# An MoE and BitNet kernel on one core: expert results weighted when they are evicted and added to a token table in DRAM, instead of stored and gathered by token

## The chip, the cores and the metric

The kernel runs on one core of a Trainium2 chip. The metric is the device time of one execution in microseconds (us), as a median of several runs. The core has TensorE (PE in the profile, and PEld for its weight loads), VectorE (DVE), ScalarE (ACT), GpSimd (POOL) and SyncE (SP, which here only issues DMAs). Every indirect DMA, one whose rows are picked by a list of indices, is issued by POOL. Work on different engines is ordered by semaphores alone: an engine waits until a semaphore has reached a count.

## The reference

The input x is [2, 1024, 256] in float32, so there are 2048 tokens of width 256. Four steps follow one another:

```python
h = x + relu(x @ w_down[b]) @ w_up[b]              # adapter, weights scaled by the condition
logits = h @ Wg                                     # 8 experts, each token takes its best two
w1, w2 = gate1 / (gate1 + gate2), gate2 / (gate1 + gate2)
xe[expert, place] += h                              # each expert has room for C = 1024 tokens
ye = gelu(xe @ W1 + b1) @ W2 + b2                   # per expert, 256 -> 1024 -> 256
x2 = x + ye[idx1, pos1] * (w1 * keep1) + ye[idx2, pos2] * (w2 * keep2)
y = x2 @ weight(cond) + bias(cond)                  # a linear layer of rank 30 made from the condition
out = x2 + bitlinear(silu(depthwise_conv(bitlinear(y))))
```

Here `keep` is 0 for a token that found no room, and bitlinear quantises its input per token and its weights to three values.

## The kernel before

The program is written by hand for each engine: five functions, one for each engine, in which instructions stand in the order of issue. Nothing reorders them. It runs in four stages.

**Token stage.** There are 16 tiles of 128 tokens. For each tile PE makes the adapter's output (L1320), DVE adds x (`h_tok`, L955), PE transposes it (L1329), ACT copies the transpose out (`evac_h`, L671) and cuts a high half in float16 (`h_cut`, L672), POOL makes the low half (L573), and PE makes the logits (L1335). SP stores the halves into the DRAM table `h_rows` (L472), one row of 1 KB for each token. When all tiles are done ACT cuts the first expert's weights into halves and scales them (L675, L697, four pieces), and POOL makes their low halves (L578, four pieces).

**Routing.** DVE finds the two best experts of each token (L964 to L976), PE counts places (L1369 to L1378), and DVE turns places into slots (L979 to L991) and one-hot tables (L1001 to L1005), from which PE makes for each slot the token that fills it (`slot_token`, L1016). DVE then plans the experts' turns (`plan`) and after that computes the tokens' two shares (L1067 to L1073). POOL gathers tile 0 (`gather`, L586 and L589). It waits for `u_in`, the end of a chain of small DMAs that SP has queued (L480, L484), before it enters its loop.

**Expert stage.** An expert has up to 8 tiles of 128 slots. Only experts that have tokens take a turn. Tiles alternate between two sets of buffers (v = 0, 1). For one tile POOL copies the slot's tokens (L586) and gathers their rows (L589), PE transposes them (`turn_tile`, L1405), DVE copies them out (L1061), PE makes the hidden layer with 48 matmuls (L1434), ACT applies gelu (L736), DVE cuts halves (L1089, L1091), PE makes the result with 24 matmuls (L1450), and DVE evicts it with b2 added (L1100). PE's order is hidden(T), turn_tile(T+1), result(T), hidden(T+1). SP stores each result into `y_rows`, by slot (L518), and fills the slots of experts without tokens (L498).

**Second half.** When all results are stored, POOL gathers for each of eight steps (a step is two tiles of tokens) the two results of each token, four indirect DMAs a step (L625). DVE weights and adds them (`combine`, L1134 and L1143), which gives x2 in `x_sb`. A step then goes through a chain: PE transposes x2 (`turn_x2`, L1466), ACT copies (`evac_x2`, L774), PE projects down (L1475), ACT adds the bias (L781), PE projects up (L1484), DVE finds the scales (L1149 to L1153), ACT rounds (L789), DVE quantises (L1171 to L1180), PE transposes (L1494), ACT copies (L795). In the same stretch ACT and DVE make the three-valued weights (L1120 to L1125, L754, L756) and PE and ACT transpose them (L1570, L764). Convolution, silu and the last matmuls follow.

```python
def front(k):                       # PE's part of step k
    if k < STEPS: project_down(k)
    if k + 1 < STEPS: turn_x2(k + 1)
    if k < STEPS: project_up(k)     # waits for tokens_rounded of step k - 1
    if k >= 2: turn_xq(k - 2)
```

## Time and profile before

| what | value |
|---|---|
| median of 3 runs | 443.22 us (440.8 to 444.65) |
| the profiled execution's own time | 441.27 us |
| its span, first to last instruction | 439.8 us |
| granted TensorE clock, mean | 0.856 |
| busy share PE, DVE, ACT, POOL | 78%, 66%, 51%, 26% |
| expert tiles in this input | 32, and four experts have none (4 fills of 1024 KB, `y_rows<-x_sb`) |

The 32 tiles are four experts with eight tiles each. The span leaves 1.47 us of the profiled execution's time outside. Busy shares are averages over stages with different limits, so they say little here. A row of the time line reads: start and duration in us, engine, line and operation, output and inputs, count, and in brackets the idle time before it and who ended that.

### The profile page before, as it was taken

The page shows a single profiled execution, that of the slowest core. Times are in us where ns is not written, and L with a number is a line of the kernel's source. Part 1 is how long each engine was busy: PE and PEld are TensorE (multiplying, and loading weights), DVE is VectorE, ACT ScalarE, POOL GpSimd, SP SyncE. Part 2 cuts the span into 40 slices and gives each one's busy share as a digit, 9 for nine tenths or more (in the row PEclk, how much of TensorE's full clock was granted, in tenths as well). Part 3 has the DMA queues.
Part 4 walks back from the last instruction along what each step waited for, and adds up shares of the span by engine and source line. Part 5 has one row for each costly group of instructions (what it writes and reads, how often), then busy time and mean ns, then how long its engine had stood idle before and what let it go on. Part 6 is the DMA issues. An engine that isn't in the chain of part 4 may idle for free.

```text
span 439.8 us, 10485 instructions
## 1 busy us (share of the span) xinstructions
PE 343.0 (78%) x3231; PEld 263.2 (60%) x3232; DVE 288.8 (66%) x664; ACT 222.4 (51%) x452; POOL 112.6 (26%) x145
## 2 busy tenths in 40 slices
PE   4999965179999999999999999318688672757473
PEld 4366751168988998889988999314353330424352
DVE  2321179946874577656775556544987699779977
ACT  3242374325653455446543444423474798697262
POOL 1033262131122222212222220277750000441100
PEclk9985556569999999999999999855796998698598
DMA  7961113334441444141115210123320000012105
GB/s 215 412 225 50 48 51 109 105 133 146 143 143 55 149 143 132 47 143 48 48 48 187 94 40 24 37 83 104 101 83 1 0 1 0 1 48 72 50 23 191
DMA packets 31000, 41.06 MB, mean 93 GB/s; under 512 B 6086, under 2 KB 26502, under 8 KB 30854
## 3 DMA queue, kind: packets, MB, share of 16 engines
q1 hardware_dynamic: 26758, 30.34, 20.6%
q0 software_dynamic: 4224, 10.49, 7.8%
q8 instruction: 9, 0.15, 0.1%
q14 instruction: 9, 0.07, 0.1%
HBM read 26.08 MB, written 12.64 MB: 88 GB/s over the span
## 4 chain that ended last, share of the span: by engine, by line
PE 57%; DVE 19%; issue 8%; POOL 7%; ACT 3%; DMA 3%; SPq 1%; POOLq 0%; DVEq 0%; ACTq 0%
PE ps L1434 19%; PE ps L1450 19%; POOL w_area L625 7%; DVE peak L1210 3%; PE ps L1320 3%; DVE early L1229 3%; PE ps L1335 2%; PE ps L1329 2%; PE ps L1517 2%; PE ps L1312 2%; DVE early L1200 2%; PE ps L1405 2%; DVE wdec L1200 1%; DVE x_sb L1237 1%; PE ps L1301 1%
## 5 line engine op out<-in xcount | busy, mean ns | idle before, releaser
L736 ACT ACTIVATE early<-ps,b_now 128x128 f32<-128x128 f32 x256 | 80.0, 363 | 101.1 <-PE ps L1434 96.9
L1434 PE MATMUL ps<-early,w_area 128*128 128x128 f16 x1536 | 93.1, 222 | 5.7 <-issue 4.9
L1434 PEld LDWEIGHTS ps<-early,w_area 128*128 128x128 f16 x1536 | 89.2, 99 | 10.5 <-issue 9.2
L1450 PE MATMUL ps<-w_area,early 128*128 128x256 f16 x768 | 90.1, 273 | 0.1
L1450 PEld LDWEIGHTS ps<-w_area,early 128*128 128x128 f16 x768 | 73.0, 98 | 10.1 <-DVE early L1091 1.8
L1091 DVE TENSOR_TENSOR early<-early 128x256 f16<-128x256 f32 x128 | 54.6, 426 | 4.4
L1089 DVE CAST early<-early 128x256 f16<-128x256 f32 x128 | 37.2, 291 | 26.7 <-ACT early L736 25.9
L1517 PE MATMUL ps<-h_tok,w1qT 128*128 128x512 f16 x128 | 33.1, 411 | 19.8 <-DVE early L1202 13.7
L625 POOL DMA_INDIRECT w_area<-y_rows,slot x32 | 34.4, 1075 | 30.4 <-POOLq L618 20.9
L586 POOL COPY token_now<-slot_token 128x1 int32 (+1 forms) x32 | 9.5, 296 | 125.4 <-PE ps L1405 107.3
L589 POOL DMA_INDIRECT early<-h_rows,token_now x32 | 33.2, 1037 | 24.3 <-POOL token_now L586 24.3
L1100 DVE SCALAR_TENSOR_TENSOR early<-ps,b_now 128x256 f32<-128x256 f32 x32 | 13.6, 424 | 34.0 <-PE ps L1450 34.0
L1517 PEld LDWEIGHTS ps<-h_tok,w1qT 128*128 128x128 f16 x128 | 12.5, 103 | 37.2 <-issue 24.6
L955 DVE TENSOR_TENSOR h_tok<-ps,x_sb 128x256 f32<-128x256 f32 x16 | 6.8, 424 | 27.4 <-PE ps L1320 27.4
L573 POOL TENSOR_TENSOR h_cut<-h_tok,h_cut 128x256 f16<-128x256 f32 x16 | 10.7, 669 | 43.0 <-ACT h_cut L672 43.0
L1229 DVE TENSOR_TENSOR early<-w_area,route 128x1024 int8<-128x1024 f32 x16 | 18.8, 1217 | 2.4 <-ACT route L857 2.4
L634 POOL TENSOR_TENSOR w_area<-w_area,wdec 128x1023 f32<-128x1023 f32 x2 | 5.2, 2578 | 51.0 <-ACT wdec L827 51.0
L1405 PE MATMUL ps<-ident,early 128*128 128x128 f16 x128 | 12.6, 222 | 7.2 <-issue 6.6
L1466 PE MATMUL ps<-ident,x_sb 128*128 128x128 f32 x32 | 7.4, 372 | 13.2 <-DVE x_sb L1143 13.2
L1484 PE MATMUL ps<-v_sb,wdec 30*128 30x256 f32 x32 | 10.9, 467 | 8.1 <-ACT wdec L781 8.1
L675 ACT ACTIVATE w_area<-w_area 128x1024 f16<-128x1024 f32 x16 | 16.8, 1052 | 0.0
L671 ACT ACTIVATE hT<-ps 128x256 f32<-128x256 f32 x16 | 6.1, 383 | 20.8 <-PE ps L1329 20.8
(220 smaller groups left out, 537.0 us busy)
## 6 DMA issues: line engine op xcount, KB each, us to landing
w_area<-in_L_ffn_W_dram SPq DMA_DIRECT2D x8, 1024.0 KB, 5.3
y_rows<-early SPq DMA_DIRECT2D x32, 128.0 KB, 1.7
y_rows<-x_sb SPq DMA_DIRECT2D x4, 1024.0 KB
wdec<-in_L_cond_W_dec_dram SPq DMA_DIRECT2D x1, 3855.0 KB, 17.1
x_sb<-in_x_dram SPq DMA_DIRECT2D x4, 512.0 KB, 5.3
h_rows<-h_cut SPq DMA_DIRECT2D x4, 512.0 KB, 2.9
wdec<-in_L_ffn_w_dram SPq DMA_DIRECT2D x2, 1024.0 KB, 6.8
h_cut<-early POOLq DMA_DIRECT2D x8, 256.0 KB, 2.2
```

Of the source, the lines that this page charges most:

```text
L589: pool.indirect_dma_start(out=xg[v], out_offset=None, in_=h_rows, in_offset=bass.IndirectOffsetOnAxis(ap=token_now[:, v:v + 1].bitcast(U32 ...
L625: pool.indirect_dma_start(out=yg[:, s % RING, t, c, :], out_offset=None, in_=y_rows, in_offset=bass.IndirectOffsetOnAxis(ap=slot[:, c, PAI ...
L675: act.activation(w_hi[u][:, bass.ds(step * CK, CK)], raw[u][:, bass.ds(step * CK, CK)], ACT.Copy, scale=W_SCALE).then_inc(w_high_cut, 1)
L736: ins = act.activation(g32[v][:, f * P:(f + 1) * P], hidden(f), ACT.Gelu, bias=b1_now[:, u, f:f + 1], scale=1.0 / W_SCALE)
L1089: dve.tensor_copy(g_hi[v][:, a:z], g32[v][:, a:z]).then_inc(g_high_cut[v], 1)
L1091: dve.tensor_tensor(g_lo[v][:, a:z], g32[v][:, a:z], g_hi[v][:, a:z], ALU.subtract).then_inc(g_low_cut[v], 1)
L1100: dve.scalar_tensor_tensor(out=y_sb[v], in0=ps[:, 4 + v, 0:D], scalar=1.0 / W_SCALE, in1=b2_now[:, u, :], op0=ALU.mult, op1=ALU.add).then_ ...
L1229: dve.tensor_tensor(q8[b][:, f, :], gact[b][:, f, :], scale_row[:, :], ALU.mult).then_inc(chunk_int8, 1)
L1405: ins = pe.transpose(dst[:, m * P:(m + 1) * P], xg[v][:, m * P:(m + 1) * P], ident16[:, :])
L1434: ins = pe.matmul(dst, w[u][:, c * F + f * P:c * F + (f + 1) * P], xgT[v][:, (part_x * DC + c) * P:(part_x * DC + c + 1) * P], start=(m == ...
L1450: ins = pe.matmul(ps[:, 4 + v, 0:D], g[v][:, f * P:(f + 1) * P], w[u][:, WN + f * D:WN + (f + 1) * D], start=(f == 0 and m == 0), stop=(f ...
L1517: ins = pe.matmul(unit_banks(n)[:, half * BLK:(half + 1) * BLK], w1qT[:, m % DC, f * P:(f + 1) * P], xqT[:, m, t:t + BLK], start=(m == 0), ...
```

## The change

Four things change together.

1. `y_rows`, its 32 stores, its fills, the 32 gathers and `combine` are gone. In their place stands `x2_rows`, a DRAM table with a row for each token, which SP fills with x in the token stage (2 MB, and 512 KB of spare rows for empty slots). When a result is evicted, DVE scales it by the share of each of its rows, and POOL adds the tile to its tokens' rows by an indirect DMA with an addition (`add_result`). Before that POOL keeps the tile's row numbers (`save_row`), since the gather of the next tile overwrites them. Each addition waits until the addition before it has landed. In the end SP loads x2 back, in eight DMAs of 256 KB.
2. A row of `h_rows` is wider: 272 words instead of 256. The last 16 are the token's shares for the eight experts, and the same divided by 256. DVE makes them right after its choice of experts, ahead of the slots, and SP stores them as 2048 pieces of 64 bytes behind the stores of x. The table's rows are in another order (partition first). ACT takes the share of the tile's expert out of the gathered row ahead of gelu, and multiplies b2 by it behind gelu.
3. The cuts of the first expert's weights move into the token stage, behind tiles 6, 9, 12 and 14 (`FIRST_CUTS`).
4. PE transposes tile 0 before it waits for the plan.

```diff
@@ token stage, POOL
+                if i in FIRST_CUTS:
+                    step = FIRST_CUTS.index(i)
+                    pool.wait_ge(w_scaled, step + 1)
+                    part_of = slice(step * CK, (step + 1) * CK)
+                    pool.tensor_tensor(w_lo[0][:, part_of], raw[0][:, part_of], w_hi[0][:, part_of], ALU.subtract).then_inc(w_low_cut, 1)
@@ token stage, SP
+            sp.dma_start(x2_rows[T:T + 4 * P, :].rearrange("(p i) d -> p i d", p=P), x_sb[:, 0:4, :]).then_inc(x_rows_out, 16)
+            sp.dma_start(x2_by_tile, x_sb[:, :, :]).then_inc(x_rows_out, 16)
+            sp.dma_start(h_rows[T:T + P, D:ROW], x_sb[:, 0, 0:2 * E]).then_inc(shares_out, 16)
+            sp.wait_ge(shares_made, 2)
+            sp.dma_start(h_by_tile[:, :, D:ROW], shares.rearrange("p i s e -> p i (s e)")).then_inc(shares_out, 16)
@@ POOL, the new functions
+            def save_row(v, m):
+                pool.wait_ge(result_added[v], pool.snap(16 * m + 16))
+                pool.wait_ge(weight_picked[v], m)
+                pool.sem_inc(row_free, 1)
+                pool.tensor_copy(row_of_result[:, v:v + 1], row_now[:, v:v + 1]).then_inc(row_saved[v], 1)
+                pool.wait_ge(row_saved[v], m)
+            def add_result(v, m, others_added):
+                pool.wait_ge(result_done[v], pool.snap(m + 1))
+                pool.wait_ge(result_added[1 - v], others_added)
+                pool.sem_inc(rows_free, 1)
+                pool.wait_ge(x_rows_out, 32)
+                pool.indirect_dma_start(out=x2_rows, out_offset=bass.IndirectOffsetOnAxis(ap=row_of_result[:, v:v + 1].bitcast(U32), axis=0),
+                                        in_=y_sb[v], in_offset=None, compute_op=ALU.add).then_inc(result_added[v], 16)
@@ expert loop, ACT
+                                    act.wait_ge(rows_gathered[v], 16 * m + 16)
+                                    act.wait_ge(result_done[v], m + 1)
+                                    act.activation(weight_now[:, v, :].unsqueeze(2), shares_now[v][:, :, bass.ds(e, 1)], ACT.Copy).then_inc(weight_picked[v], 1)
...
+                                    act.activation(b2_weighted[v], b2_now[:, u, :], ACT.Copy, scale=weight_now[:, v, 1:2]).then_inc(b2_weighted_done[v], 1)
@@ expert loop, DVE
-                                    dve.wait_ge(result_out[v], m * 16 + 16)
+                                    dve.wait_ge(result_added[v], m * 16 + 32)
-                                    dve.scalar_tensor_tensor(out=y_sb[v], in0=ps[:, 4 + v, 0:D], scalar=1.0 / W_SCALE, in1=b2_now[:, u, :],
+                                    dve.scalar_tensor_tensor(out=y_sb[v], in0=ps[:, 4 + v, 0:D], scalar=weight_now[:, v, 0:1], in1=b2_weighted[v],
@@ after the experts, SP
+            sp.wait_ge(results_all_added, 1)
+            for s in range(STEPS):
+                sp.dma_start(x_sb[:, PAIR * s:PAIR * (s + 1), :], x2_by_tile[:, PAIR * s:PAIR * (s + 1), :]).then_inc(x2_in[s], 16)
```

In POOL's expert loop, one tile of buffer set 0 was a copy and a gather; the rows before are:

```order
L606 COMPARE_AND_BRANCH
L607 REGISTER_ALU
L607 COMPARE_AND_BRANCH
L585 REGISTER_ALU [waits h_rows_out,table_done]
L585 ISA
L586 ISA [waits rows_turned0]
L586 COPY token_now<-slot_token 128x1
L589 DMA early<-h_rows,token_now 128x512 [waits tile_tokens0,h_rows_out]
L607 UNCONDITIONAL_BRANCH
```

The same tile now is (`row_of_result` keeps the rows of the tile before last of this buffer set, and `x_rows` is `x2_rows`):

```order
L640 COMPARE_AND_BRANCH
L643 REGISTER_ALU x2
L643 COMPARE_AND_BRANCH
L611 ISA
L614 COPY row_of_result<-row_now 128x1 [waits result_added0,weight_picked0]
L596 REGISTER_ALU [waits h_rows_out,table_done,row_saved0]
L597 ISA [waits rows_turned0]
L597 COPY row_now<-slot_token 128x1
L600 DMA early<-h_rows,row_now 128x272 [waits tile_tokens0,shares_out]
L620 REGISTER_ALU [waits result_done0]
L620 ISA
L623 DMA x_rows<-early,row_of_result 2560x256 [waits result_added1,x_rows_out]
```

The gather now stands between two other steps, and behind the addition of the other buffer set, which waits for a result and for the addition before it.

At the end of POOL's loop stood the 32 gathers of results:

```order
L416 TENSOR_LOAD plan
L614 TENSOR_LOAD n_taken
L614 ISA x2
L616 REGISTER_ALU
L616 ISA
L616 REGISTER_ALU [waits result_out0]
L616 ISA
L617 ISA [waits result_out1]
L625 DMA w_area<-y_rows,slot 128x256 [waits blank_out,y_rows_done]
L625 DMA w_area<-y_rows,slot 128x256 x15
L625 DMA w_area<-y_rows,slot 128x256 [waits x2_done]
L625 DMA w_area<-y_rows,slot 128x256 x3
```

There now stand the additions of the last two tiles and the wait for all of them:

```order
L614 COPY row_of_result<-row_now 128x1 [waits result_added0,weight_picked0]
L619 REGISTER_ALU [waits row_saved0]
L620 REGISTER_ALU [waits result_done0]
L620 ISA
L623 DMA x_rows<-early,row_of_result 2560x256 [waits result_added1,x_rows_out]
L656 COMPARE_AND_BRANCH
L614 COPY row_of_result<-row_now 128x1 [waits result_added1,weight_picked1]
L619 REGISTER_ALU [waits row_saved1]
L620 REGISTER_ALU [waits result_done1]
L623 DMA x_rows<-early,row_of_result 2560x256 [waits result_added0,x_rows_out]
L656 UNCONDITIONAL_BRANCH
L660 REGISTER_ALU
```

The next work of POOL is then a convolution of the last stage; the loads of x2 stand on SP.

On ACT the end of the token stage was two copies for the last tile, and then the pieces of the first weights:

```order
L671 ACTIVATE hT<-ps 128x256 [waits logits_summed,h_turned]
L672 ACTIVATE h_cut<-h_tok 128x256
L690 ACTIVATE b1T<-ps 128x64 [waits b1_turned]
L675 ACTIVATE w_area<-w_area 128x1024 [waits expert_in0]
L697 ACTIVATE w_area<-w_area 128x1024 [waits w_high_cut]
L675 ACTIVATE w_area<-w_area 128x1024
L697 ACTIVATE w_area<-w_area 128x1024 [waits w_high_cut]
L675 ACTIVATE w_area<-w_area 128x1024
```

Now the last piece stands ahead of the last tile's copies:

```order
L705 ACTIVATE hT<-ps 128x256 [waits logits_summed,h_turned]
L706 ACTIVATE h_cut<-h_tok 128x256
L705 ACTIVATE hT<-ps 128x256 [waits logits_summed,h_turned]
L706 ACTIVATE h_cut<-h_tok 128x256
L709 ACTIVATE w_area<-w_area 128x1024
L727 ACTIVATE w_area<-w_area 128x1024 [waits w_high_cut]
L705 ACTIVATE hT<-ps 128x256 [waits logits_summed,h_turned]
L706 ACTIVATE h_cut<-h_tok 128x256
L735 ACTIVATE b1T<-ps 128x64 [waits b1_turned]
```

The last tile's copies moved behind the last pair of pieces, and `b1T` is now followed by no piece of weights; the first three pairs stand further up, between other tiles.

## Rows read from the trace of the kernel before

**Rows 1.** The page's chain that ended last, its share of the span by line.

```profile
PE ps L1434 19%; PE ps L1450 19%; POOL w_area L625 7%; DVE peak L1210 3%; PE ps L1320 3%; DVE early L1229 3%; PE ps L1335 2%; PE ps L1329 2%; PE ps L1517 2%; PE ps L1312 2%; DVE early L1200 2%; PE ps L1405 2%; DVE wdec L1200 1%; DVE x_sb L1237 1%; PE ps L1301 1%
```

**Rows 2.** Busy us by stage: PE, PEld, DVE, ACT, POOL; then PEclk, DMA, GB/s.

```profile
96.00:279.30 183.30, 177.62 (x2380) 162.87 (x2377) 120.28 (x325) 89.10 (x263) 38.87 (x58) 1.00 0.29 96
279.30:293.90 14.60, 0.38 (x2) 0.30 (x2) 7.28 (x13) 5.58 (x4) 9.02 (x7) 0.60 0.21 63
293.90:341.30 47.40, 37.46 (x172) 20.25 (x172) 32.51 (x105) 22.82 (x39) 25.40 (x26) 0.73 0.25 73
```

**Rows 3.** Time line of the routing: the first weights on POOL, the choice on DVE.

```profile
60.48 8.64 POOL L578 TENSOR_TENSOR w_area<-w_area 128x1024 f16<-128x1024 f32 x4 [3.55 <-ACT w_area L697]
...
60.44 0.29 DVE L967 TENSOR_TENSOR route<-route,top 128x128 f32<-128x128 f32 x1
60.76 2.10 DVE L968 TENSOR_TENSOR route<-route,rank 128x128 f32<-128x128 f32 x1
...
67.06 2.09 DVE L976 TENSOR_TENSOR gap<-top 128x16 f32<-128x16 f32 x1
69.08 0.17 DVE L979 TENSOR_SCALAR queue<-best 128x32 f32<-128x32 f32 x1
```

**Rows 4.** Time line from the slot table to the second tile.

```profile
82.60 0.22 DVE L1016 CAST slot_token<-ps 128x64 int32<-128x64 f32 x1
...
90.08 0.18 POOL L586 COPY token_now<-slot_token 128x1 int32 x1 [4.26 <-issue]
...
95.81 0.40 PE L1405 MATMUL ps<-ident,early 128*128 128x128 f16 x4 [0.66 <-DMA early<-h_rows,token_now]
```

**Rows 5.** Time line of one expert tile.

```profile
140.42 2.85 PE L1434 MATMUL ps<-early,w_area 128*128 128x128 f16 x48 [1.07 <-issue]
...
143.11 0.39 PE L1405 MATMUL ps<-ident,early 128*128 128x128 f16 x4
...
143.76 0.34 POOL L586 COPY token_now<-slot_token 128x1 int32 x1 [4.88 <-PE ps L1405]
...
144.85 1.05 POOL L589 DMA_INDIRECT early<-h_rows,token_now  x1 [0.76 <-POOL token_now L586]
...
146.16 0.42 DVE L1100 SCALAR_TENSOR_TENSOR early<-ps,b_now 128x256 f32<-128x256 f32 x1 [1.10 <-PE ps L1450]
```

**Rows 6.** Us from issue to landing: the gather L589, then a 256 KB DMA.

```profile
DMA to landing us min/median/max: 2.6/2.8/5.1
...
out_dram<-x_sb SPq DMA_DIRECT2D x8, 256.0 KB, 2.2
```

**Rows 7.** DMA queues from 20 to 30 us, with the smallest pieces.

```profile
DMA packets 2546, 2.79 MB, mean 279 GB/s; under 512 B 2428, under 2 KB 2458, under 8 KB 2458
```

**Rows 8.** Time line from the last result to the first step.

```profile
278.89 0.42 DVE L1100 SCALAR_TENSOR_TENSOR early<-ps,b_now 128x256 f32<-128x256 f32 x1 [0.98 <-PE ps L1450]
...
283.12 0.16 DVE L1113 TENSOR_SCALAR w_mean<-ps 128x2 f32<-128x2 f32 x1 [3.81 <-issue]
...
288.84 2.00 ACT L756 ACTIVATE h_cut<-wdec,unround_col 128x2048 f16<-128x2048 f32 x1 [2.70 <-DVE wdec L1125]
...
293.98 1.09 PE L1466 MATMUL ps<-ident,x_sb 128*128 128x128 f32 x4 [12.19 <-DVE x_sb L1143]
...
295.19 0.60 ACT L774 ACTIVATE wdec<-ps 128x512 f32<-128x512 f32 x1 [4.35 <-PE ps L1466]
```

**Rows 9.** Time line of the steps: one gather, four of eight projections up.

```profile
295.48 0.95 POOL L625 DMA_INDIRECT w_area<-y_rows,slot  x1 [0.30 <-issue]
...
299.85 2.07 PE L1484 MATMUL ps<-v_sb,wdec 30*128 30x256 f32 x4
...
320.07 1.12 PE L1484 MATMUL ps<-v_sb,wdec 30*128 30x256 f32 x4
...
324.10 1.12 PE L1484 MATMUL ps<-v_sb,wdec 30*128 30x256 f32 x4 [0.34 <-ACT wdec L781]
...
341.35 1.13 PE L1484 MATMUL ps<-v_sb,wdec 30*128 30x256 f32 x4 [0.56 <-ACT wdec L781]
```

221 lines of the change are left out of this document (106 added, 115 removed).

## The prediction

> **What bounds the kernel now.** I read the chain that ended last first. Its shares by line [rows 1] name two matmul lines with 19% each, and then one line of POOL, the gathers of results (L625), with 7% of 439.8 us, some 31 us. Everything else is at 3% or less. The busy times by stage [rows 2] show why a kernel whose PE is 78% busy has a POOL line in its chain: from 96 to 279 us PE is busy for 177.6 of 183.3 us at the full clock of 2.4 GHz, so the expert stage is PE's alone; from 279 to 294 us it does nothing, and from 294 to 341 us it works 37.5 of 47.4 us at a mean clock of 0.73. The change is to be judged in four places: the way to the first expert tile, the 183 us in which nothing may be added to PE's path, the wait behind the last result, and the eight steps.
>
> **Way to the first expert tile.** Before, POOL makes the low halves of the first weights in one block from 60.48 to 69.12 us, and in it DVE's operations of the routing grow [rows 3]: an operation of 0.29 us ahead of the block, and four inside it of about 2 us (the first 2.10 at 60.76, the last 2.09 at 67.06). From the first of them to the next operation (L979, 69.08) it is 8.3 us. After, that stretch holds four large operations (0.29 and a gap of 0.03, 1.3 us) and a small one (0.17 as L979, with the gap 0.2); two exponentials on ACT, taken as a large and a small one with 0.26 of handover each way (1.0); and ten operations of the shares, which stood behind the plan and now stand here, four large (1.3) and six small (1.2). The sum is 5.0, a gain of 3.3 us. It is reduced because the last pieces of weights on ACT now stand ahead of the last tile's copies: at POOL's 2.16 a piece that is 2.2 at most, and nothing while PE has the logits of earlier tiles to do; I take 0.6. The end of POOL's last piece may still meet a DVE operation (0.3), and the slot table has one operation more (0.2): **2.2 us** remain. The other weight pieces lie between tiles, where PE is the bound and ACT and POOL mostly wait; I cost them at nothing.
>
> Does that gain reach PE? The second tile is what PE waits for at 95.81 [rows 4], and its gather follows POOL's loop entry at 90.08, behind the plan and behind `u_in`. The plan moves with the slot table (82.60). Tile 0 is turned before the plan, but the second tile still comes from the gather, so I count nothing for it. `u_in` is on SP's queue, which now has 2.5 MB of x and 2048 pieces of 64 B in front of it. From 20 to 30 us that queue moved 2.79 MB with 2428 pieces under 512 B [rows 7]. So 2.5 MB and 2048 pieces should take no more than 10 us, from about 60 to 70, and the slot table needs them at 80. I cost this at nothing; if writes of such pieces took four times what the 10 us hold, `u_in` would come some 5 us late and cost 3. Bounds of this part: a gain of 3.3, a loss of 1.
>
> **Expert stage.** What is removed from it was on SP's queue and cost PE nothing. What is added: on ACT a pick and a product, on DVE other operands for the same eviction, on POOL a copy and an addition. ACT is busy for 89 of 183 us [rows 2], so two short operations a tile have room. POOL is the question, because the gather of tile T+1 now stands behind the addition of tile T-2, which waits for that tile's eviction. One tile takes some 5.6 us (177.6 busy us of PE over 32 tiles). From PE's transpose at 143.11 to the end of that tile's eviction at 146.58 [rows 5] it is 3.5 us. So two tiles, 11.2 us, leave 7.7 us from an eviction to the landing of the gather of three tiles later. The way is: wake-up 0.3 and the addition's issue, taken as a gather's (1.05); copy of the old rows 0.34; copy of the new ones 0.34 with 0.5 of handovers; 0.76 until the gather; 2.8 to landing [rows 5, 6]. That is 6.1 us, and 1.6 us of room. The slowest gather took 5.1 us [rows 6], beside a load of weights; such a gather would be 0.7 us late. Six loads fall into this stage and POOL reads the plan anew at three changes of expert, so I take **+1.0 us**, bounds 0 and +6.6.
>
> The additions themselves form a chain, each behind the landing of the last. No row shows one. From below it is a gather of the same 128 rows of 1 KB, 2.8 us from issue to landing. From above, since each row is read, added to and written, twice that, 5.6. I take 3.5, nearer to the gather, since the count and size of pieces are the gather's. With 0.3 of wake-up this is under 5.6 and hidden. By the Trainium skill (DMA: Bandwidth & Descriptors, Anatomy of one DMA) a DMA of this path costs 2.0 us and its bytes at 436 GB/s; an estimate from that, 2.3 us behind 1.05 of issue, is 3.35, and with it the sum below would be 0.3 us less. The same page (Rules for kernel authors) wants any two accumulating DMAs on the same bytes ordered by the first one's semaphore, which is why this chain can't be made to overlap; what that could cost is the second rival, and no run here shows it yet.
>
> **Behind the last result.** It ends at 279.31 [rows 8], 1.2 us earlier after (278.1). ACT and DVE then make the three-valued weights; ACT is done at 290.84, so at 289.6 after. The first copy of x2 on ACT stands behind that, at 295.19 before, since it waited for gathers and for `combine`. After, x2 comes by another way: DVE needed 3.81 us from its last eviction past two empty turns [rows 8], 1.9 each; POOL has four and one more read of the plan, 9.5 us, from the addition of tile 29 on (11.2 us ahead of the last result, and 1.9 for itself). So the addition of tile 30 is issued about 0.6 us behind the last result, lands 3.5 later, and that of tile 31 lands 3.8 after that. SP's load takes 2.2 as a 256 KB transfer [rows 6], PE's transpose 1.1, and handovers to SP, PE and ACT 0.26 each. Sum: 11.9, so 290.0, level with the weights' 289.6. The start moves from 294.0 (295.19 shifted by the 1.2) to 290.0: **4.0 us** gained. With an addition of 5.6 us it is 4.2 less, which leaves nothing. A further **0.8 us** comes because the first projection up no longer waits for the second pair's `combine`.
>
> **The eight steps.** From the first to the last projection up are 41.5 us, seven periods of 5.9 [rows 9]. POOL alone held them to 5.0 (four gathers of 0.95 and gaps of 0.3), and `combine` sat on DVE. Where neither waited, the period was 4.03 us (320.07 to 324.10): projection, scales, rounding, copy of z, in a ring. Seven of those are 28.2. But PE must be granted its full clock for it: the same projection took 2.07 us at 299.85 and 1.12 at 320.07. PE's 37.46 us in this stretch at a mean clock of 0.73 [rows 2] are 27.3 at full clock and 54.7 at 1.2 GHz; in the latter case PE, and not the ring, sets 47.9 us (41.5 by 54.7 / 47.4). PE stood still before it, so its first period will be slow (6), the last holds half a unit of the next matmul (6.5), and ACT's copies of weights fill three; I take 34.5: **7.0 us** gained, bounds 13.3 gained and 6.4 lost. The last stage, 98 us, keeps its work and its order.
>
> **Sum.** -2.2 + 1.0 - 4.0 - 0.8 - 7.0 = -13.0 on the profiled execution's 441.27: 428.3 us. That execution lies 1.95 us under the median of the runs shown, so I forecast a median of **430 us**. The measurement tells apart about 1%, 4.4 us: 438.8 and 447.7 are the edges.
>
> **Rivals.** First, as forecast, 423 to 437: 0.60; better than that, with the steps near their ring and no late gather, under 423: 0.07.
>
> Second, **slower: the chain of additions becomes the bound.** Its place is POOL's wait ahead of the addition, its price (landing + 0.3 - 5.6) for each of 32 tiles, and it decides from a landing of 5.7 us on, where 32 times 0.41 eats the 13.0. At 7 us it is 54 us: 482, and 484 as a median. For it speaks that a row must be read in DRAM before it is written; against it that the gather, with as many pieces, needs 2.8 and that the 5.1 were beside other traffic. 0.13.
>
> Third, **gathers come late in every tile**, because the addition in front of them in POOL's queue delays them: at 8.5 us instead of 7.7 the tile takes (8.5 + 3.5) / 2 = 6.0, 0.4 more, 12.8 us for 32 tiles instead of the 1.0. Then 440, and 442 as a median: no difference. For it speaks that the room is 1.6 us and two waits lie on the way. 0.12.
>
> Fourth, **the steps do not get shorter**, because PE is left at 1.2 GHz or another wait takes the gathers' place: +6.4 instead of -7.0, so 441.7, and 443.6 as a median. For it speaks the 0.73 of this stretch; against it that PE idles less where no gather is waited for. 0.08.
>
> **How the numbers follow.** The likeliest case gives 430. The range 422 to 443 leaves out the second rival and a few hundredths on the lower side. Faster by over 1%: the first case and the better one, 0.67, and a third of the third and fourth rivals, where they hold only in part, 0.07, together 0.74. Within 1%: the rest of these two, 0.12. Slower: 0.14, the second rival and a hundredth more of the fourth.
>
> **What the changed profile would show.** The four routing operations on DVE at 0.3 us each; the slot table near 80.4; the second tile's transpose near 93.6; a tile period still near 5.6 with PE waiting for no DMA; an addition's landing under 5.3; ACT's first copy of x2 within 1 us of the end of its weight work; periods of the projection up near 4.2 once the clock is full. The forecast is wrong if PE's transposes of gathered tiles wait, if POOL's addition waits for a landing rather than for an eviction, or if the steps' PE rows stay at twice their fast time.

## The result and the profile after

The changed kernel takes 422.89 us (median of 4 runs, 421.58 to 427.84) against 442.01 for the kernel before on the same chip (4 runs, 437.96 to 444.65): ratio 0.962, 95% interval 0.950 to 0.974. Faster, by more than forecast: 430 was the forecast, and 422 the low end of its range, 0.9 us under the measured median. The profiled execution took 422.41 us (span 420.7), 18.86 less than the one before.

First the chain that ended last, share of the span by line (before: [rows 1]):

```profile
PE ps L1473 16%; PE ps L1457 13%; DVE peak L1237 3%; PE ps L1345 3%; DVE early L1256 3%; DMA x_rows<-early,row_of_result 3%; DMA early<-h_rows,row_now 3%; PE ps L1507 2%; PE ps L1354 2%; PE ps L1360 2%; PE ps L1337 2%; DVE early L1227 2%; PE ps L1540 2%; DVE early L1138 2%; DVE wdec L1227 1%
```

POOL's gathers of results (7% before) are gone from it; two DMAs of POOL, the additions and the gathers of rows, have come in with 3% each. Busy time by stage, columns as in [rows 2]: expert stage, wait behind the last result, first step, eight steps.

```profile
94.00:276.80 182.80, 176.01 (x2346) 158.53 (x2343) 123.72 (x322) 106.12 (x324) 94.69 (x120) 1.00 0.35 75
276.80:288.20 11.40, 1.46 (x6) 1.02 (x6) 5.51 (x8) 5.58 (x4) 1.55 (x1) 0.65 0.34 95
288.20:291.80 3.60, 2.84 (x8) 1.24 (x8) 0.00 (x0) 1.06 (x2) 0.00 (x0) 0.50 0.86 310
291.80:322.50 30.70, 27.22 (x162) 15.62 (x161) 20.48 (x77) 21.51 (x37) 0.00 (x0) 0.91 0.01 3
```

POOL's busy time in the expert stage has grown from 38.87 to 94.69 us, and PE's full clock there is untouched. The steps have no POOL at all, and PE's granted clock in them is 0.91. It was 0.73 in the stretch of [rows 2], which takes in the start of the first step, and 0.76 from the first projection up to the last.

The routing on DVE, and POOL's last piece of the first weights with what follows it (time lines; before: [rows 3]):

```profile
55.20 0.29 DVE L1009 COPY route<-ps 128x128 f32<-128x128 f32 x1 [4.30 <-PE ps L1360]
...
56.19 0.64 DVE L1013 TENSOR_TENSOR route<-route,rank 128x128 f32<-128x128 f32 x1
...
59.34 0.28 DVE L1020 TENSOR_TENSOR route<-route,top 128x128 f32<-128x128 f32 x1
...
62.73 0.17 DVE L1037 TENSOR_SCALAR queue<-best 128x32 f32<-128x32 f32 x1
```

```profile
53.88 2.12 POOL L589 TENSOR_TENSOR w_area<-w_area 128x1024 f16<-128x1024 f32 x1 [1.36 <-ACT w_area L727]
55.97 0.71 POOL L584 TENSOR_TENSOR h_cut<-h_tok,h_cut 128x256 f16<-128x256 f32 x1
```

Only one operation takes longer (0.64, the others 0.28 to 0.32). It starts when POOL's last piece of the weights has ended, and lies beside POOL's low half of the last token tile (L584). Slot table and turn of the second tile (before: [rows 4]):

```profile
76.62 0.23 DVE L1073 SCALAR_TENSOR_TENSOR slot_token<-ps,empty 128x64 int32<-128x64 f32 x1
```

```profile
90.33 0.40 PE L1430 MATMUL ps<-ident,early 128*128 128x128 f16 x4 [1.12 <-DMA early<-h_rows,row_now]
```

One turn of POOL in the expert stage (before: [rows 5]), and what the additions waited for and how long they took to land:

```profile
143.75 1.60 POOL L623 DMA_INDIRECT x_rows<-early,row_of_result  x1 [2.37 <-DVE early L1149]
144.77 0.88 POOL L614 COPY row_of_result<-row_now 128x1 int32<-128x1 int32 x1
145.99 0.23 POOL L597 COPY row_now<-slot_token 128x1 int32 x1 [0.34 <-POOL row_of_result L614]
146.98 1.00 POOL L600 DMA_INDIRECT early<-h_rows,row_now  x1 [0.77 <-POOL row_now L597]
149.25 1.60 POOL L623 DMA_INDIRECT x_rows<-early,row_of_result  x1 [1.27 <-DVE early L1149]
```

```profile
  DVE early L1149: 42.8, 23
  DMA x_rows<-early,row_of_result: 12.0, 5
...
DMA to landing us min/median/max: 3.7/3.8/6.5
```

In these two turns POOL has 2.37 and 1.27 us left, in which it waits for DVE's eviction. Of the 32 additions 23 wait for an eviction and five for a landing. Behind the last result, one view for each engine (before: [rows 8]):

```profile
276.31 0.48 DVE L1149 SCALAR_TENSOR_TENSOR early<-ps,weight_now,peak 128x256 f32<-128x256 f32 x1 [0.99 <-PE ps L1473]
```

```profile
278.21 1.55 POOL L623 DMA_INDIRECT x_rows<-early,row_of_result  x1 [2.74 <-DMA x_rows<-early,row_of_result]
```

```profile
283.81 3.66 SPq L544 DMA_DIRECT2D x_sb<-x_rows  x8
```

```profile
287.01 1.09 PE L1489 MATMUL ps<-ident,x_sb 128*128 128x128 f32 x4 [7.93 <-DMA x_sb<-x_rows]
```

```profile
286.00 2.00 ACT L801 ACTIVATE h_cut<-wdec,unround_col 128x2048 f16<-128x2048 f32 x1 [2.75 <-DVE wdec L1174]
288.22 0.60 ACT L819 ACTIVATE wdec<-ps 128x512 f32<-128x512 f32 x1 [0.21 <-PE ps L1489]
```

ACT ends its weights at 288.00 and copies x2 at 288.22. The steps' projections up on PE (before: [rows 9]):

```profile
291.82 2.07 PE L1507 MATMUL ps<-v_sb,wdec 30*128 30x256 f32 x4
...
297.49 1.13 PE L1507 MATMUL ps<-v_sb,wdec 30*128 30x256 f32 x4
301.40 1.12 PE L1507 MATMUL ps<-v_sb,wdec 30*128 30x256 f32 x4 [0.67 <-ACT wdec L826]
...
317.53 1.13 PE L1507 MATMUL ps<-v_sb,wdec 30*128 30x256 f32 x4 [0.79 <-ACT wdec L826]
322.47 0.69 PE L1507 MATMUL ps<-v_sb,wdec 30*128 30x256 f32 x2 [0.56 <-ACT wdec L826]
```

Periods of 5.67, 3.91, four of 4.03 and 4.94: 30.65 us from the first to the last, 41.5 before.

All executions can be cut at the same marks. The table gives us between them: the start of DVE's copy of the logits; PE's turn of the second tile; the end of the last eviction; ACT's first copy of x2; the first projection up; the last one; the end of the span.

| kernel | logits at | to 2nd tile | to last result | to x2 copy | to first up | eight steps | rest |
|---|---|---|---|---|---|---|---|
| before | 57.85 | 37.96 | 183.50 | 15.88 | 4.66 | 41.50 | 98.45 |
| changed | 55.20 | 35.13 | 186.46 | 11.43 | 3.60 | 30.65 | 98.23 |
| cuts_after | 54.55 | 40.94 | 185.99 | 11.56 | 3.61 | 31.10 | 98.35 |
| cuts_only | 58.12 | 33.03 | 183.59 | 15.69 | 5.09 | 42.00 | 98.38 |
| gathers_back | 57.90 | 35.27 | 189.47 | 15.82 | 4.94 | 37.96 | 98.24 |
| sums_back | 58.63 | 35.33 | 188.21 | 13.29 | 3.60 | 34.53 | 98.21 |
| both_back | 57.83 | 34.98 | 185.94 | 17.61 | 4.78 | 46.32 | 98.24 |
| gathers_two | 55.67 | 34.91 | 186.55 | 13.26 | 3.61 | 29.50 | 99.60 |
| plain_store | 57.86 | 35.12 | 186.53 | 11.52 | 3.60 | 28.98 | 98.19 |
| no_pick | 54.91 | 35.06 | 187.25 | 11.34 | 3.61 | 28.96 | 98.17 |
| own_landing | 54.78 | 35.03 | 262.40 | 15.25 | 3.61 | 29.20 | 98.23 |
| add_twice | 55.01 | 36.52 | 215.64 | 12.56 | 3.61 | 29.30 | 98.16 |
| x2_pool | 58.45 | 35.36 | 187.36 | 11.26 | 3.60 | 30.67 | 98.20 |
| x2_early | 58.12 | 35.22 | 186.14 | 10.76 | 3.60 | 29.23 | 98.13 |

The profiled execution of gathers_back took 441.29 us where its median is 434.72, so its parts are upper ends.

So the 19.1 us between the spans are -2.65 ahead of the logits, -2.83 on the way to the second tile, +2.96 in the expert stage, -4.45 behind the last result, -1.06 up to the first projection up, -10.85 in the steps, -0.22 in the rest.

### The profile page after: what moved, and what is told of

Read it like the earlier page. It is cut to its first block, busy times and chain, and to the rows that moved or that the text cites. A ratio compares the mean times of both kernels' runs of the same rounds, so it can differ in the third digit from the quotient of the medians.

```text
span 420.7 us, 10739 instructions
## 1 busy us (share of the span) xinstructions
PE 334.4 (79%) x3231; PEld 258.5 (61%) x3232; DVE 274.4 (65%) x635; ACT 240.1 (57%) x516; POOL 144.2 (34%) x183
## 4 chain that ended last, share of the span: by engine, by line
PE 50%; DVE 21%; issue 12%; DMA 7%; ACT 5%; SPq 2%; POOLq 1%; DVEq 1%; POOL 0%; ACTq 0%
PE ps L1473 16%; PE ps L1457 13%; DVE peak L1237 3%; PE ps L1345 3%; DVE early L1256 3%; DMA x_rows<-early,row_of_result 3%; DMA early<-h_rows,row_now 3%; PE ps L1507 2%; PE ps L1354 2%; PE ps L1360 2%; PE ps L1337 2%; DVE early L1227 2%; PE ps L1540 2%; DVE early L1138 2%; DVE wdec L1227 1%
## 5 line engine op out<-in xcount | busy, mean ns | idle before, releaser
L1473 PE MATMUL ps<-w_area,early 128*128 128x256 f16 x768 | 91.1, 273 | 1.2 <-DVE early L1140 0.6
L1473 PEld LDWEIGHTS ps<-w_area,early 128*128 128x128 f16 x768 | 71.7, 98 | 13.7 <-DVE early L1140 4.6
L623 POOL DMA_INDIRECT x_rows<-early,row_of_result x32 | 52.0, 1626 | 57.9 <-DVE early L1149 42.8
L1138 DVE CAST early<-early 128x256 f16<-128x256 f32 x128 | 40.3, 315 | 24.1 <-ACT early L778 23.6
L600 POOL DMA_INDIRECT early<-h_rows,row_now x32 | 32.4, 1011 | 24.8 <-POOL row_now L597 24.8
L1149 DVE SCALAR_TENSOR_TENSOR early<-ps,weight_now,peak 128x256 f32<-128x256 f32 x32 | 15.5, 484 | 35.8 <-PE ps L1473 35.8
L614 POOL COPY row_of_result<-row_now 128x1 int32<-128x1 int32 x32 | 24.2, 756 | 5.0 <-issue 5.0
L584 POOL TENSOR_TENSOR h_cut<-h_tok,h_cut 128x256 f16<-128x256 f32 x16 | 10.8, 672 | 28.7 <-ACT h_cut L706 28.6
L784 ACT ACTIVATE peak<-b_now,weight_now 128x256 f32<-128x256 f32 x32 | 16.2, 506 | 0.0
L1118 DVE COPY early<-ps 128x512 f16<-128x512 f16 x32 | 13.6, 425 | 3.6 <-PE ps L1430 3.0
L1345 PE MATMUL ps<-w_area,early 64*128 64x256 f32 x32 | 15.1, 567 | 0.0
## 6 DMA issues: line engine op xcount, KB each, us to landing
x_rows<-x_sb SPq DMA_DIRECT2D x1, 2048.0 KB, 10.1
```

The source lines that it names most:

```text
L600: pool.indirect_dma_start(out=row_in[v], out_offset=None, in_=h_rows, in_offset=bass.IndirectOffsetOnAxis(ap=row_now[:, v:v + 1].bitcast(U ...
L614: pool.tensor_copy(row_of_result[:, v:v + 1], row_now[:, v:v + 1]).then_inc(row_saved[v], 1)
L623: pool.indirect_dma_start(out=x2_rows, out_offset=bass.IndirectOffsetOnAxis(ap=row_of_result[:, v:v + 1].bitcast(U32), axis=0), in_=y_sb[v ...
L1138: dve.tensor_copy(g_hi[v][:, a:z], g32[v][:, a:z]).then_inc(g_high_cut[v], 1)
L1345: pe.matmul(ps[:, 5 + i % 2, 0:D], actT[:, i * P:(i + 1) * P], w_up[:, i // TB, :], start=True, stop=True).then_inc(up_summed, 1)
L1473: ins = pe.matmul(ps[:, 4 + v, 0:D], g[v][:, f * P:(f + 1) * P], w[u][:, WN + f * D:WN + (f + 1) * D], start=(f == 0 and m == 0), stop=(f ...
```

## The experiments

**Where the first weights are cut.** cuts_after is the changed kernel with POOL's low halves and ACT's pieces behind the token stage again; cuts_only is the kernel before with nothing but the move:

```diff
 for i in range(NT):                      # POOL, cuts_after
     ... h_low_cut ...
-    if i in FIRST_CUTS: w_lo of step FIRST_CUTS.index(i)
+for step in range(Q): w_lo of step
```

> The changed kernel, with the first weights cut behind the token stage again. Theory (POOL's low halves beside DVE's routing stretched it): from the logit copy to the last choice 11 us instead of 7.5, four routing operations near 2 us instead of 0.3, the second tile's transpose 3 to 4 us later, and 426.5 us in all (425 to 428) against 422.9. The logit copy itself starts where it did (55.2, or up to 0.6 earlier), since what lies ahead of it is not the change's. Rival A (the second tile waits for the gather's other inputs): within 1 us of 422.9. Rival B (all 5.5 us gained ahead of the second tile come from this part): 428.4, with the logit copy late as well.

> The kernel before, with nothing changed but the first weights cut in the token stage. Theory: the four routing operations fall to 0.3 us, the slot table is ready 2.7 to 3.7 us earlier, and the whole takes 3 us less than the kernel before (ratio 0.991 to 0.995). Rival A: no difference, since the second tile waits for something else. Rival B: 5.5 us less (ratio 0.9875).

cuts_after: 427.84 us, ratio 0.972 (0.966 to 0.978); cuts_only: 436.44, ratio 0.992 (0.987 to 0.997). The way from the logits to the second tile is 40.94 against 35.13 in one pair and 33.03 against 37.96 in the other: the place of the cuts is worth 5.8 and 4.9 us, more than the 3 to 4 expected and with rival B's size, but not its reason, since the copy of the logits did not move with it. The totals lie within the theory's ranges all the same. DVE and POOL in cuts_after:

```profile
57.47 2.26 DVE L1013 TENSOR_TENSOR route<-route,rank 128x128 f32<-128x128 f32 x1
59.76 0.28 DVE L1014 TENSOR_REDUCE best<-route 128x16 f32<-128x128 f32 x1
60.08 1.78 DVE L1015 TENSOR_TENSOR mask<-rank,best 128x128 f16<-128x128 f32 x1
```

```profile
57.45 8.53 POOL L589 TENSOR_TENSOR w_area<-w_area 128x1024 f16<-128x1024 f32 x4 [3.83 <-ACT w_area L727]
```

Beside POOL's pieces an operation of DVE with two inputs takes 1.78 to 2.26 us instead of 0.29, and the reduction between them, with one input, 0.28. The Trainium skill (SBUF — State Buffer, Who interferes with whom) has a rule for it: a DVE instruction with two inputs in SBUF and a GpSimd instruction that reads SBUF contend, the later one waits for the earlier to end, and a reduction takes no part in it. The trace agrees.

The changed kernel keeps only 2.83 of this because the ten share operations and the wait for the exponentials now stand on the way: from L1020 (59.34) to L1037 (62.73) 3.4 us.

**What held the steps.** Three kernels put back parts of what was removed: gathers_back lets POOL bring x2 by four gathers a step (the second pair into a spare place), sums_back lets DVE do four operations a step of the old shape, which add zero, both_back does both. gathers_two halves the gathers.

```diff
-sp.dma_start(x_sb[two tiles], x2_by_tile[two tiles])          # SP, per step
+for t in range(PAIR):                                         # POOL, gathers_back
+    for dst in (x_sb[:, i, :], spare_x[:, i, :]):             # gathers_two: x_sb alone
+        pool.indirect_dma_start(out=dst, in_=x2_rows, in_offset=token_rows[:, i])
+def sums(s):                                                  # DVE, sums_back
+    part[t] = x_sb[i] * zero + x_sb[i];  x_sb[i] = part[t] * zero + part[t]
```

> The changed kernel, but x2 comes back by POOL's gathers, four a step as before (two into x2, two into a spare place), instead of SP's loads. Theory (the gathers set the steps' period, and with it PE's clock): periods of the projection up of 5.0 us or more instead of 4.03, 35 to 42 us from the first to the last instead of 30.65, mean granted clock there 0.75 to 0.85 instead of 0.92; 427 to 434 us in all. Rival (DVE's sums held the steps): periods stay at 4.0 to 4.2 and the time within 1.5 us of 422.9.

> The changed kernel with four operations of DVE a step put back (of the shape of the sums that were removed; they add zero), x2 by SP's loads. Theory (gathers, not sums, set the period): 1.8 us more of DVE in a ring in which DVE is busy for about 3.3 of 4.03 us: periods of 4.3 to 4.6, 1 to 4 us in all, 424 to 427. Rival (the sums set it): periods near 5 and the clock down, 430 or more.

> The changed kernel with both put back: x2 by POOL's four gathers a step, and four sums (of zero) a step on DVE. By then the gathers alone gave 37.96 us from the first projection up to the last and the sums alone 34.5, against 30.65 and 41.5 before. Theory (either alone lengthens the period, together they give the old steps): 40 to 43 us, the first copy of x2 on ACT 15.5 to 16.5 us behind the last result, mean clock in the steps 0.78 or less, and 436 to 441 us in all. Rival (the gathers hide the sums): 38 us in the steps and about 434.5 in all, as with the gathers alone.

> The changed kernel with x2 loaded by POOL's gathers, two a step and not four (none into the spare place). With four, the first copy of x2 came 15.8 us behind the last result and the steps took 37.96 us in an execution that was itself 6 us above its median. Theory (the number of gathers, at 1.25 us each on POOL, sets the period): two a step take 2.5 us, less than the ring's 4.03, so the steps are back to 29 to 31 us, the first copy of x2 comes 13 to 14.5 us behind the last result, and the whole is 425 to 428.5 us. Rival (gathers and their landing delay every step whatever their number): steps of 35 us or more and 431 or more in all.

| kernel | median us | ratio to before | steps, us | to x2 copy |
|---|---|---|---|---|
| gathers_back | 434.72 | 0.987 (0.981 to 0.993) | 37.96 | 15.82 |
| sums_back | 432.17 | 0.981 (0.974 to 0.987) | 34.53 | 13.29 |
| both_back | 447.23 | 1.015 (1.006 to 1.025) | 46.32 | 17.61 |
| gathers_two | 428.04 | 0.969 (0.961 to 0.978) | 29.50 | 13.26 |

The steps by busy time, columns as above: sums_back, then gathers_back, then both_back.

```profile
299.00:333.60 34.60, 29.19 (x162) 16.14 (x161) 28.17 (x97) 22.01 (x37) 0.00 (x0) 0.86 0.00 1
```

```profile
303.40:341.40 38.00, 33.27 (x162) 18.20 (x161) 22.16 (x77) 22.42 (x37) 20.66 (x22) 0.75 0.27 80
```

```profile
301.10:347.50 46.40, 38.53 (x162) 20.98 (x161) 30.43 (x101) 21.77 (x37) 23.84 (x21) 0.66 0.20 62
```

Either part alone lengthens the steps. With the sums DVE is busy for 28.17 of 34.6 us; four of the periods are 4.51 or 4.52, and the last 6.58: the steps take 3.9 us more than in the changed kernel, plus 1.9 behind the last result, where two sums stand ahead of PE's first turn. The step term fits the expectation (4.3 to 4.6); the total, 432.17, is above its 427. Of the 11.1 us between the two profiled executions 3.4 lie ahead of the logits and 1.8 in the expert stage, neither of them touched by this edit; 5.74 are the sums'. With the gathers the periods are 3.9 to 7.9, PE's clock is 0.75 and the steps are at most 7.3 us longer, with at most 4.4 more ahead of them; the total is 0.7 above the expected range. With two gathers a step the steps are 29.5 us, no longer than in the changed kernel: it is the number of POOL's issues that counts, not the way by which x2 comes. So neither part alone set the old period: the rival of gathers_back (sums only) fell, and of sums_back's rival only the total came true, not its periods near 5.

both_back is above both of its expectations, and slower in the steps than the kernel before by 4.8 us. Four of its periods, 6.12 to 6.16, are POOL's turn: one of four issues a step takes twice as long there, beside DVE's cast, and DVE's sums wait for these gathers. The two periods ahead of them, 6.69 and 6.62, begin with a projection of 2.07 us, so at the lower clock. POOL, then DVE:

```profile
315.40 0.95 POOL L669 DMA_INDIRECT x_sb<-x_rows,token_rows  x1 [0.30 <-issue]
316.66 2.10 POOL L669 DMA_INDIRECT w_area<-x_rows,token_rows  x1 [0.30 <-issue]
```

```profile
316.78 0.49 DVE L1237 CAST wdec<-wdec 128x256 f16<-128x256 f32 x2
```

In [rows 9] the issue is 0.95, and of the kernel before's 32 only one within the steps reached 2 us (at 324.89). Four such issues against one make some 3.4 of the 4.8 us (an estimate, at 1.15 more for each). Why they are long is not shown: all four begin 0.09 to 0.17 us ahead of a cast, but in the kernel before two issues that begin 0.05 us ahead of one (at 314.88 and 319.89) took 0.95. How far the two parts share the 10.85 us is therefore not settled by these runs to better than their sizes alone, 7.3 and 3.9, whose sum is 11.2. The trace of the kernel before adds which of the two its steps waited for. There the chain that ended last goes through POOL's gathers from 294.23 us to the landing of the last at 328.70, and DVE's sums stand in it only behind that landing.

**What the additions cost in the expert stage.** plain_store stores the results without adding (the sum over experts and x is left out). no_pick takes ACT's two operations away and evicts with the constants of before (the weighting is left out).

```diff
-in_=y_sb[v], in_offset=None, compute_op=ALU.add)       # plain_store, in add_result
+in_=y_sb[v], in_offset=None)
-act.activation(weight_now ...);  act.activation(b2_weighted ...)     # no_pick
-scalar=weight_now[:, v, 0:1], in1=b2_weighted[v]
+scalar=1.0 / W_SCALE, in1=b2_now[:, u, :]
```

> The changed kernel, but the results are stored by the indirect DMA and not added (the sum over the two experts and x is left out). Theory (the 3 us lost in the expert stage come from the additions: their issue on POOL disturbs DVE, and the first landed late): issue near 1.0 instead of 1.6 us, landing near 2.8 instead of 3.8, and from the second tile's turn to the last eviction 183.5 to 185 us instead of 186 to 186.5; the wait behind the last result 1 to 2 us shorter only if SP follows POOL there. Rival (ACT's pick and product cost the 3 us): 186 to 186.5 stay.

> The changed kernel without ACT's pick of the shares and its product with the second bias (the weighting is left out: DVE evicts with the constant operands of before). Theory (the stage's loss comes from POOL's additions and copies): 186 us from the second tile's turn to the last eviction, as with them (185.5 to 186.5). Rival (ACT's two operations make the pieces of weights late in the tiles that carry them): 184 to 185, with the periods of the 10th to 13th and the 18th to 21st tile back to those of the kernel before.

plain_store 423.20 us, ratio 0.960 (0.952 to 0.968); no_pick 421.32, ratio 0.956 (0.949 to 0.965). The additions without adding:

```profile
L623 POOL DMA_INDIRECT x_rows<-early,row_of_result x32: 986/998/1157, 99.4 to 280.4; - x32
...
DMA to landing us min/median/max: 2.4/2.5/6.6
```

Issue 1.0 instead of 1.6 us, landing 2.5 instead of 3.8, as expected; but the stage is 186.53 and 187.25, no shorter than 186.46. Both expectations looked at the whole stage, and its first quarter hides the answer. From the start of the first eviction to that of the ninth: 47.00 us before and 46.99 in cuts_only, then 48.50 in the changed kernel and 47.81 to 49.34 in cuts_after, sums_back, both_back, gathers_two, plain_store, no_pick, x2_pool and x2_early: 0.8 to 2.3 more, different each time. From the ninth to the last it repeats within 0.2: 132.73 before and 132.83 in cuts_only; 134.04 in the changed kernel and 133.96 to 134.12 in cuts_after, sums_back, both_back, gathers_two, x2_pool and x2_early; **133.29** in plain_store and **133.45** in no_pick. So of 1.3 us there, adding instead of storing costs 0.75 and what no_pick takes away 0.6: neither of the two theories alone. no_pick takes away ACT's two operations, and with their operands an eviction of 0.48 us becomes one of 0.42 again; these two were not told apart. The first quarter holds the first landings (the slowest, 6.5 us). In the changed kernel PE waits there for late gathers, 0.46 us at 108.66 and 0.21 at 132.61, so 0.67 of its 1.5 us. In plain_store it does not wait for any, and loses 0.8 all the same; that rest is not explained.

**The room in POOL's turn.** own_landing lets POOL wait behind each addition for that addition's own landing; add_twice issues a second addition, to spare rows, right behind the first.

```diff
     in_=y_sb[v], in_offset=None, compute_op=ALU.add).then_inc(result_added[v], 16)
+pool.wait_ge(result_added[v], 16 * m + 32)                                   # own_landing
+pool.indirect_dma_start(out=x2_rows at spare_rows[:, 2 + v], in_=y_sb[v],    # add_twice
+                        compute_op=ALU.add).then_inc(extra_added[v], 16)
```

> The changed kernel, but POOL waits behind each addition for that addition's landing before it goes on to the next gather. Theory (an eviction may be followed by its gather's landing 7.7 us later at no cost, by 6.1 us as it is): the way grows from 6.1 to about 8.7 us, the tile period becomes (8.7 + 3.5) / 2 = 6.1 instead of 5.8, and the whole takes 8 to 14 us more: 431 to 437. Rival A (there is more room than that): within 3 us of 422.9. Rival B (a landing in the chain is paid in full, 3.8 us a tile): 120 us more.

> The changed kernel, but each result is added a second time, to spare rows, by an addition issued right behind the first with no wait between them (two more ahead of the first tile). Theory (POOL's own turn is the limit: 4.5 us of issues, copies and handovers a tile in a period of 5.8): one more issue of 1.0 to 1.6 us fills the turn, so the tile period grows by 0 to 0.4 us and the whole takes 2 to 13 us more than the changed kernel: 425 to 436. Rival A (the room of 7.7 us from an eviction to the landing of the gather, of which 6.1 are used, decides): 0 to 1 us more. Rival B (additions hold up one another in memory, so the chain of landings decides): 30 us more or worse.

own_landing: 500.89 us, ratio 1.134 (1.123 to 1.145); add_twice: 457.05, ratio 1.036 (1.026 to 1.046). POOL in own_landing, then in add_twice:

```profile
138.61 0.33 POOL L598 COPY row_now<-slot_token 128x1 int32 x1 [0.34 <-POOL row_of_result L615]
139.71 1.00 POOL L601 DMA_INDIRECT early<-h_rows,row_now  x1 [0.77 <-POOL row_now L598]
141.01 1.60 POOL L624 DMA_INDIRECT x_rows<-early,row_of_result  x1 [0.30 <-issue]
146.91 0.19 POOL L615 COPY row_of_result<-row_now 128x1 int32<-128x1 int32 x1 [4.30 <-issue]
147.43 0.18 POOL L598 COPY row_now<-slot_token 128x1 int32 x1 [0.33 <-POOL row_of_result L615]
148.40 1.00 POOL L601 DMA_INDIRECT early<-h_rows,row_now  x1 [0.78 <-DVE early L1152]
149.70 1.60 POOL L624 DMA_INDIRECT x_rows<-early,row_of_result  x1 [0.30 <-issue]
```

```profile
142.03 1.71 POOL L625 DMA_INDIRECT x_rows<-early,row_of_result  x1 [0.30 <-issue]
144.05 1.55 POOL L629 DMA_INDIRECT x_rows<-early,spare_rows  x1 [0.30 <-issue]
145.03 0.78 POOL L616 COPY row_of_result<-row_now 128x1 int32<-128x1 int32 x1
...
147.13 1.03 POOL L602 DMA_INDIRECT early<-h_rows,row_now  x1 [0.81 <-POOL row_now L599]
148.47 1.59 POOL L625 DMA_INDIRECT x_rows<-early,row_of_result  x1 [0.30 <-issue]
```

In own_landing the expected 8 to 14 us more became 78. The expectation priced the path from an eviction to a landing; what binds is POOL's own turn: 22 of the 32 additions no longer wait for an eviction. From one addition to the next it is 8.7 us here (7.2 to 10.1 in the first 29 turns): 5.9 from the addition's issue to the next operation (3.8 of landing, and the loop's own instructions behind it, which ran beside the transfer until then; from 141 to 200 us this part is 4.4 to 5.9), then copies, handovers and the gather, 2.8. The time falls between the 6.1 a tile of the theory and the 3.8 more a tile of rival B. In add_twice the landing stays at 3.8, so additions to different rows don't hold one another up in memory; POOL's turn is 6.44 us (142.03 to 148.47), again without a wait, as for 25 of the 32 additions, where it was 5.5 (143.75 to 149.25) with 1.27 of waiting in it: the second issue adds 2.0, since it begins only when the first is through, while a copy may start 1.0 behind it. The theory named the right limit but gave it 0 to 0.4 us a tile, where 0.8 came (153.16 us from the ninth eviction to the last, 134.04 in the changed kernel); the time was rival B's, the reason was not.

**What comes level behind the last result.** x2_pool loads x2 from POOL's queue; x2_early has DVE clip the first weights sooner as well, and is a try at a faster kernel.

```diff
-sp.dma_start(x_sb[two tiles], x2_by_tile[two tiles])                # both
+pool.dma_start(x_sb[two tiles], x2_by_tile[two tiles])
+dve.tensor_scalar(bit_raw[:, 0:WN], ...).then_inc(w1_clipped, 1)    # x2_early: moved ahead of
 dve.tensor_scalar(tern[:, WN:2 * WN], r, ROUND, ...)                # this operation
```

> The changed kernel with x2 loaded from POOL's queue, which is through some 1.7 us earlier than SP's. Theory (x2 and the three-valued weights come level behind the last result): PE turns x2 1 to 2 us earlier, ACT's first copy of x2 still follows its last weight operation at 11.2 to 11.5 us behind the last result, and the time stays within 1 us of the changed kernel's. Rival (x2 by SP is what is late): the copy comes 1.5 us earlier and the whole with it.

> As x2_pool, and DVE clips the first of the three-valued weights ahead of the last operation on the second instead of behind it, so that ACT's last weight operation starts 1.0 us earlier. Theory (level: only both together help): ACT's first copy of x2 10.0 to 10.5 us behind the last result instead of 11.4, about 1 us less in all than the changed kernel, too little for the total to tell. Rival (x2 alone is late): 1 us or more already in x2_pool, and nothing more here.

x2_pool 425.58 us, ratio 0.963 (0.953 to 0.972); x2_early 425.58, ratio 0.965 (0.955 to 0.975). To ACT's copy of x2 it is 11.26 and 10.76 instead of 11.43. ACT in x2_early:

```profile
287.57 2.00 ACT L800 ACTIVATE h_cut<-wdec,unround_col 128x2048 f16<-128x2048 f32 x1 [1.62 <-DVE wdec L1171]
290.24 0.60 ACT L818 ACTIVATE wdec<-ps 128x512 f32<-128x512 f32 x1 [0.67 <-PE ps L1488]
```

PE turns x2 0.7 us sooner than in the changed kernel in both, where 1 to 2 were expected. Earlier x2 alone gives 0.17, with the weights earlier too 0.67 (10.0 to 10.5 were expected, 10.76 came), and then PE's turn of x2 is what ACT waits for (0.67). The two ways are level, as forecast. The 0.67 is under what the total can tell: neither kernel beats the changed one.

## Why the prediction held, and where it missed

**The mechanism** was the forecast's: PE's expert stage hardly touched, three gains around it, no rival. The time came out with some luck: 422.89 lies 0.9 us inside the range, and just under the 423 at which the forecast's own case begins, in the case that had a chance of 0.07. The steps' 3.85 us and 2.65 us ahead of the logits pulled one way, the expert stage's 1.96 the other.

Of the rivals the second, additions as the bound, needed a landing from 5.7 us on; it is 3.8 (3.5 taken, bounds 2.8 to 5.6), and POOL waits for a landing 5 times in 32. The estimate of 3.35 worked out there from the Trainium skill (DMA: Bandwidth & Descriptors, Anatomy of one DMA) lies between the 2.5 of a plain store and the 3.8 of an addition; the measurement decides. The third, gathers late in every tile, fell: in the tiles from the ninth on the whole grows by 1.3 us over 23 tiles. Its room was smaller than priced, though. From the end of an eviction to the issue of the next gather it is 4.2 us in the median where 3.3 was priced, since the addition goes out 0.98 us behind the eviction and not 0.3. With a gather's 2.8 to land, 7.0 of the 7.7 us are used (an estimate), not 6.1. Two signs of a wrong forecast were seen in small: the two waits of PE for a gather, 0.67 us, and the five of POOL for a landing. own_landing shows that both had substance: that one wait in POOL's queue makes 78 us.

**The way to the second tile**: 2.2 forecast, 2.83 in this pair of executions. The slot table comes 3.33 sooner behind the logits (24.75 before, 21.42 after), where 2.8 was priced (3.3 less 0.3 and 0.2), and from there to the second tile it is 0.5 more (13.21 before, 13.71 after), where nothing was priced. So there is no sign that `u_in` came late. PE's earlier turn of tile 0, the fourth part of the change, was not tried alone; the second tile still waits for its gather (1.12 us), so no gain of it is seen there. The move of the weights' pieces costs 0.27 and 0.65 ahead of the logits (cuts_only against before, changed against cuts_after, pairs of like clock), about the 0.6 priced.

The slot table itself stands at 76.62 where 80.4 was forecast, but 2.65 of that goes with the clock and not with the change: the copy of the logits lies at 54.55 to 55.67 us in six of fourteen executions and at 57.83 to 58.63 in the other eight, whichever the code. PE's granted clock from 22 to 30 us, columns as in [rows 2], in the kernel before, then in the changed one:

```profile
22.00:30.00 8.00, 7.91 (x36) 4.38 (x34) 2.49 (x6) 3.34 (x9) 2.59 (x4) 0.98 0.74 245
```

```profile
22.00:30.00 8.00, 7.91 (x42) 4.97 (x40) 2.78 (x7) 4.03 (x11) 3.12 (x5) 1.00 0.69 232
```

It was 1.00 in all six early executions and 0.88 to 0.98 in all eight late ones; by 40 us it has fallen to the lower level of 1.2 GHz in all (0.50 to 0.64 in the mean from 30 to 40 us), with PE busy throughout. What makes it fall sooner in some was not found.

**Expert stage**: +1.0 forecast, +2.96 measured, within its bounds (0 and 6.6). The term was priced as late gathers beside loads. It is 1.3 of lasting cost, half of it from adding and half from the weighting (ACT's two operations and the longer eviction), both costed at nothing in the prediction, and 0.8 to 2.3 in the first eight tiles, of which late gathers are a part (0.67 in the changed kernel).

**Behind the last result**: 4.0 forecast, 4.45 measured, and level with the weights as forecast (ACT copies 0.22 behind its last weight operation). The path was another than priced. The addition of tile 30, priced at 0.6 us behind the last result, went out 3.1 us ahead of it (273.68), and the last one at 278.21. x2's loads waited for SP's own way out of its loop (283.81): from 276.89 on the chain that ended last stands on SP, with four reads of the plan (L431) of 1.15 us each. In plain_store, where a store lands 1.3 us sooner, this wait is no shorter (11.52).

**First projection up**: 0.8 forecast, 1.06 measured.

**The steps** are the term that was mis-sized: 34.5 us forecast, 30.65 measured, 10.85 gained instead of 7.0. The first period was 5.67 as forecast (6), but ACT's copies of the weights in the next three cost nothing (3.91, 4.03, 4.04) and the last was 4.94 and not 6.5. The reasons given, POOL's 5.0 and `combine` on DVE, both stand: 7.3 (at most) and 3.9 when put back alone. That PE is granted more of its clock was right (0.91, and 0.86, 0.75 and 0.66 with the sums, the gathers and both put back). The projection takes 1.12 from the second step on, where two of the eight took 2.07 in the kernel before, the first and the third ([rows 9] has the first). Some 1.7 us go with the clock at the start of the steps, which differs from execution to execution: with a first projection of 2.07 the steps take 30.65 to 31.10 (changed, x2_pool, cuts_after), with one of 1.12 or 1.13 they take 28.96 to 29.50 (no_pick, plain_store, gathers_two). What of the 10.85 us is the clock's and what is waiting was not separated.

## What to carry to other kernels

Cost a wait or a DMA that is put on an engine's queue by that engine's whole turn, issue, handovers and loop instructions included, and not only by the path of the data behind it: here 3.8 us of landing, harmless beside the turn, became 2.4 us a tile inside it. Where two removed works sat on different engines of one ring, price the ring without both and let the copies that fill it ride beside it, before adding them to it. When a sum is set beside one pair of executions, cut both at the same marks first: 2.65 of 19 us here lay ahead of the logits, where executions of the same code differ by as much.

## What the runs showed of the hardware

An adding indirect DMA of 128 rows of 1 KB takes POOL 1.60 us to issue and lands 3.8 us after its issue began; the same without adding 1.00 and 2.5. Two additions in a row start 1.9 us apart in the median (1.86 to 2.13). A copy of 128 numbers on POOL takes 0.18 us alone and 0.88 when it starts 1.0 us after an addition's issue began; beside a plain issue it averaged 0.23. A gather's issue of 0.95 us took 2.10 beside a cast on DVE in four steps of both_back. The Trainium skill (SBUF — State Buffer, SBUF: two separate sides) tells of such a case: while DVE runs an operation that takes the ports it shares with GpSimd, POOL can't write the descriptors of its DMAs. The trace agrees in these four steps only; in the kernel before two of the three issues that begin 0.05 us ahead of a cast took 0.95.
